# Attention score maxima from four of six bf16 products, computed as pairs of 64-row matmuls in quads

### What is the reference?

```python
# B = 4 sequences of 512 tokens, 256 channels, 16 heads of 16, context of 128 channels
q, k, v    = heads(x @ Wq + bq), heads(x @ Wk + bk), heads(x @ Wv + bv)      # x is layer-normed
att        = where(causal, q @ k.T * scale, -inf)
y          = softmax(att) @ v
qc, kc, vc = heads(x @ Wcq + bcq), heads(ctx @ Wck + bck), heads(ctx @ Wcv + bcv)
y          = y + softmax(qc @ kc.T * scale) @ vc                             # not masked
x          = x + tanh(g_xattn) * (y @ Wp + bp)
x          = x + tanh(g_ffn) * moe(layernorm(x))      # 1 shared expert, 8 routed, top 2
```

### What does the change do?

The maxima are taken from the scores of four slots (64 rows) in place of six (96 rows). A step is now a quad: for two heads, the causal scores from rows 0 to 63 and the unmasked ones from rows 64 to 127, issued one behind the other, each into banks of its own. The 128x128 mask matmul becomes two of 64 rows, with 128 and 64 columns. All eight quads of a unit stand between key score 0 and key score 1, where a max step stood before; the max step between key scores 2 and 3 is gone. VectorE still does 16 reductions of the same widths, now unmasked and causal in turn. A quad waits until both reductions of the quad before it have ended. The stack's slots lie in another order for this, the unmasked query stack reaching over all 128 rows with zeros in some, and twelve small memsets on GpSimd, one behind each of the first twelve splits, replace two large ones.

```diff
 def quad_max(u, r, n):                                       # VectorE
+    qt, pair = a_quad(n)                                     # qt = 3 - n // 2, pair = n % 2
+    dve.wait_ge(a_cross, 8 * u + n + 1)
+    dve.tensor_reduce(maxes[:, r, 1, 2 * pair:2 * pair + 2, qt], ps[:, A_BANK + 2:A_BANK + 4, :], AX,
+                      ALU.max).then_inc(a_maxed, 1)
+    dve.wait_ge(a_self, 8 * u + n + 1)
+    dve.tensor_reduce(maxes[:, r, 0, 2 * pair:2 * pair + 2, qt], ps[:, A_BANK:A_BANK + 2, 0:P * qt + P], AX,
+                      ALU.max).then_inc(a_maxed, 1)
...
+def score_quad(u, g, n):                                     # TensorE
+    qt, pair = a_quad(n)
+    keys = P * qt + P
+    pe.wait_ge(a_maxed, AMAX0 + 16 * u + 2 * n)
     for s in range(2):
+        h, own, cross = 2 * pair + s, ps[:, A_BANK + s], ps[:, A_BANK + 2 + s]
+        tok = slice(P * qt, P * qt + P)
+        pe.matmul(own[:, 0:keys], stk[main_rows(0), g, 0, h, tok], stk[main_rows(0), g, 1, h, 0:keys],
+                  start=True, stop=False)
+        mm = pe.matmul(cross, stk[main_rows(1), g, 2, h, tok], stk[main_rows(1), g, 3, h], start=True, stop=True)
+        if s:
+            mm.then_inc(a_cross, 1)
+        pe.matmul(own[:, keys - P:keys], ident_b[0:HALF], causal_b[0:HALF], start=False, stop=False)
+        mm = pe.matmul(own[:, keys - HALF:keys], lower_b[:], causal_b[0:HALF, 0:HALF], start=False, stop=True)
+    mm.then_inc(a_self, 1)
...
-    pe.matmul(ps[:, bank, q0:SEQ], stk[0:STACKED, g, 2 * y + 1, h, P * j:P * j + P],
-              stk[0:STACKED, g, 2 * y, h, q0:SEQ], start=True, stop=True).then_inc(b_scores, 1)
+    pe.matmul(ps[:, bank, q0:SEQ], stk[stack_rows(y), g, 2 * y + 1, h, P * j:P * j + P],   # 98 rows causal,
+              stk[stack_rows(y), g, 2 * y, h, q0:SEQ], start=True, stop=True).then_inc(b_scores, 1)  # 128 not
...
         key_scores(b, g, v, 0)
-            score_unit(G * b + g + 2, ahead_b, ahead_g, 2 * v)
+            score_quad(G * b + g + 2, ahead_g, v)
         key_scores(b, g, v, 1)
...
         key_scores(b, g, v, 2)
-            score_unit(G * b + g + 2, ahead_b, ahead_g, 2 * v + 1)
         key_scores(b, g, v, 3)
...
-for half in range(2):                                        # GpSimd, before the first split
-    pool.memset(key_ones(half), ONE_PAIR).then_inc(ones_rows, 1)
...
+    if s < len(FILLS):                                       # GpSimd, behind split s, 12 fills
+        (lo, hi), g, t, value = FILLS[s]
+        pool.wait_ge(split_low, s + 1)
+        pool.memset(stk_words[lo:hi, g, t], value).then_inc(ones_rows, 1)
+        pool.wait_ge(ones_rows, s + 1)
```

More of the change, by code:

```diff
@@ L40 @@
 SLOTS = 6
-ROWS = HD * SLOTS
-STACKED = ROWS + 2
+HALF = P // 2
+MAIN = 4 * HD
+MAX_AT = (HD * SLOTS, HALF // 2)
 SCALE = float(HD) ** -0.5
@@ L88, in build @@
         causal_b = sb("causal_b", [P, P], BF16)
+        lower_b = sb("lower_b", [HALF, P], BF16)
         before = sb("before", [P, P])
@@ L122, in build @@
         ONE_PAIR = float(np.uint32(0x3F803F80).view(np.float32))
-        stk_pairs = arena[ROWS:STACKED, 0:G * 4 * G * SEQ // 2].rearrange("p (s y t w) -> p s y t w", s=G, y=2, t=2)
-        def key_ones(half):
-            return stk_pairs[:, 2 * half:2 * half + 2, :, 1].rearrange("p s y w -> p (s y) w")
+        stk_words = arena[:, 0:G * 4 * G * SEQ // 2].rearrange("p (s t w) -> p s t w", s=G, t=4)
+        FILLS = [((MAX_AT[0], MAX_AT[0] + 2), g, 1, ONE_PAIR) for g in range(G)]
+        FILLS += [((MAX_AT[1], HALF), g, 3, ONE_PAIR) for g in range(G)]
+        FILLS += [((MAX_AT[1], HALF), g, 2, 0.0) for g in range(G)]
         prob_words = cut(4 * G * SEQ)
@@ L249, in build @@
         max_in = [sem(f"max_in{g}") for g in range(G)]
-        a_scores = sem("a_scores")
+        a_cross, a_self = sem("a_cross"), sem("a_self")
         a_maxed, AMAX0 = ahead("a_maxed", 2)
@@ L303, in parts_written, with stack_rows, main_rows, unit_ahead @@
             return 16 * len(range(r, splits, SPLIT_RING))
+        def stack_rows(y):
+            return slice(0, P) if y else slice(0, MAX_AT[0] + 2)
+        def main_rows(y):
+            return slice(HALF, P) if y else slice(0, MAIN)
         def part(t, p):
             return p if t % 2 == 0 else 2 - p
-        def units_ahead(b, i):
-            return (2 * i, 2 * i + 1) if b >= BATCH - 2 and i < 8 else ()
+        def unit_ahead(b, i):
+            return b >= BATCH - 2 and i < 8
         def key_tile(v):
@@ L322, in b_bank, with a_quad @@
             return B_BANK + h % 2, 2
[L324 to L328, removed]
+        def a_quad(n):
+            return QT - 1 - n // 2, n % 2
         JOBS = [("max", 0), ("prev", "y"), ("prev", "yt0"), ("prev", "yt1"), ("prev", "z0"), ("y", 0, 1), ("prev", "z1"),
@@ L359, in _ @@
             sp.sem_inc(mrow_out, MROW0)
+            PAIRS = (((0, 0, 0), (2 * HD, 1, 0), (4 * HD, 0, 2)), ((0, 1, 1), (2 * HD, 1, 1), (4 * HD, 0, 2)))
             def load_stack(b, g, types=range(4)):
                 for t in types:
[L363 to L371, removed]
+                    for n, (at, start, step) in enumerate(PAIRS[t % 2]):
+                        row = at if t < 2 else (HALF + at if n < 2 else 0)
+                        dst = stk[row:row + 2 * HD, g, t].rearrange("p h q -> p (h q)")
+                        src = stacks[b, t, start, :, G * g:G * g + G].rearrange("d h q -> d (h q)").unsqueeze(1)
+                        if step:
+                            src = stacks[b, t, start::step, :, G * g:G * g + G].rearrange("s d h q -> d s (h q)")
+                        else:
+                            src = src.to_broadcast([HD, 2, G * SEQ])
+                        sp.dma_start(dst, src).then_inc(stack_in[g], 16)
             def max_rows_out(u, r):
@@ L382, in max_rows_in @@
                 for y in range(2):
-                    sp.dma_start(stk[ROWS:STACKED, g, 2 * y].rearrange("o h (t q) -> o (h t) q", t=QT),
+                    sp.dma_start(stk[MAX_AT[y]:MAX_AT[y] + 2, g, 2 * y].rearrange("o h (t q) -> o (h t) q", t=QT),
                                  maxrows[u, y].rearrange("c s q -> s c q")).then_inc(max_in[g], 16)
@@ L399, in _ @@
                     if (b, n) == (BATCH - 1, 5):
+                        sp.wait_ge(ones_rows, len(FILLS))
                         max_rows_in(0, 0)
@@ L676, in projections_batch @@
                         middle_rows(0, 0)
-                    for k in units_ahead(b, i):
-                        unit_max(b - 2, b - 2, k)
+                    if unit_ahead(b, i):
+                        quad_max(b - 2, b - 2, i)
                     bank = ps[:, MM_BANK + (len(OUTPUTS) * b + i) % MM_RING]
@@ L706, in first_stats, with quad_max @@
                     dve.bn_aggr(mv[:, n], stats[:, n]).then_inc(aggr_done, 1)
[L708 to L713, removed]
+            def quad_max(u, r, n):
+                qt, pair = a_quad(n)
[4 more added lines that the diff above has]
+                dve.tensor_reduce(maxes[:, r, 0, 2 * pair:2 * pair + 2, qt], ps[:, A_BANK:A_BANK + 2, 0:P * qt + P], AX,
                                   ALU.max).then_inc(a_maxed, 1)
@@ L768, in attention_batch @@
                         if not (last and g >= 2):
-                            unit_max(G * b + g + 2, g % 2, 2 * v)
-                            unit_max(G * b + g + 2, g % 2, 2 * v + 1)
+                            quad_max(G * b + g + 2, g % 2, v)
                         if v == 1 and not (last and g == G - 1):
@@ L929, in _ @@
                 pool.tensor_scalar(dst[:], src[:], 1.0, None, ALU.mult).then_inc(consts_ready, 1)
+            pool.memset(lower_b[:], 0.0).then_inc(consts_ready, 1)
+            pool.wait_ge(consts_ready, 12)
+            pool.tensor_copy(lower_b[:, HALF:P], ident[0:HALF, 0:HALF]).then_inc(consts_ready, 1)
             pool.iota(pad[:, DM:DM + 1].bitcast(I32), pattern=[[0, 1]], base=TOK, channel_multiplier=1).then_inc(pad_ready, 1)
@@ L948, in _ @@
             pool.wait_ge(rstd_step, 2)
-            for half in range(2):
-                pool.memset(key_ones(half), ONE_PAIR).then_inc(ones_rows, 1)
-                pool.wait_ge(ones_rows, half + 1)
             for s in range(NSPLIT * BATCH):
@@ L963, in _ @@
                 pool.tensor_tensor(low, rest[:, s % REST_RING], parts[:, r, 1], ALU.subtract).then_inc(split_low, 1)
-            pool.wait_ge(ones_rows, 2)
+                if s < len(FILLS):
[3 more added lines that the diff above has]
+                    pool.wait_ge(ones_rows, s + 1)
             pool.wait_ge(mm_done, BATCH * len(OUTPUTS))
@@ L1087, in _ @@
                 pe.sem_inc(s, n)
-            pe.wait_ge(consts_ready, 11)
+            pe.wait_ge(consts_ready, 13)
             def to_columns(b, k):
@@ L1148, in projections_batch @@
                     mm.then_inc(mm_done, 1)
[L1149 to L1158, removed]
-                for s in range(2):
[L1160 to L1165, removed]
+                    if unit_ahead(b, i):
```

(12 more changed lines are left out.)

### What does the profiler show before the change?

One profiled execution on the slowest core, in us unless ns is written; L12 is line 12 of the kernel. 1 busy time (PEld: TensorE's weight loads), 2 busy tenths in 40 slices (PEclk: granted clock), 3 DMA queues, 4 the chain that ended last, 5 costly groups with the idle time before them and its releaser, 6 DMA issues. The chain is left out here.

```text
span 852.2 us, 13620 instructions
## 1 busy us (share of the span) xinstructions
PE 790.0 (93%) x4108; PEld 407.0 (48%) x4109; DVE 443.1 (52%) x653; ACT 408.6 (48%) x847; POOL 235.3 (28%) x269
## 2 busy tenths in 40 slices
PE   1988979999999999999999989999899999999993
PEld 0544442333343433434353336656566666665662
DVE  4567876777768776887767113553222222222220
ACT  1342426777767666667767862222233333333331
POOL 5563441211113120221212220056222222222222
PEclk9998998999999998999999999999999999999998
DMA  8277376332323434223340105885223233222221
GB/s 239 96 188 215 121 187 164 96 86 71 83 53 94 121 96 101 60 71 89 89 101 3 58 1 173 283 277 190 89 35 48 44 43 47 46 43 45 48 43 18
DMA packets 62448, 84.23 MB, mean 99 GB/s; under 512 B 8512, under 2 KB 49216, under 8 KB 62400
## 3 DMA queue, kind: packets, MB, share of 16 engines
q1 hardware_dynamic: 51712, 70.23, 29.7%
q0 software_dynamic: 7152, 9.34, 6.8%
q10 hardware_dynamic: 3536, 4.08, 1.6%
HBM read 51.96 MB, written 31.66 MB: 98 GB/s over the span
## 5 line engine op out<-in xcount | busy, mean ns | idle before, releaser
L713 DVE TENSOR_REDUCE maxes<-ps 128x2 f32<-128x1024 f32 (+3 forms) x256 | 255.4, 1022 | 93.1 <-PE ps L1164 60.7
L541 ACT ACTIVATE arena<-ps 128x512 f32<-128x512 f32 (+3 forms) x512 | 252.0, 520 | 107.8 <-PE ps L1176 92.6
L1317 PE MATMUL ps<-arena 128*128 (+1 forms) x440 | 206.8, 593 | 0.0
L1176 PE MATMUL ps<-arena 98*128 98x512 bf16 (+3 forms) x512 | 171.2, 350 | 14.1 <-ACT arena L541 6.9
L1161 PE MATMUL ps<-arena 96*128 96x512 bf16 (+3 forms) x512 | 142.7, 349 | 3.5 <-DVE maxes L713 2.3
L1176 PEld LDWEIGHTS ps<-arena 98*128 98x128 bf16 x512 | 48.5, 98 | 158.5 <-ACT arena L541 131.5
L873 DVE SCALAR_TENSOR_TENSOR arena<-arena,ps 128x512 f32<-128x512 f32 x55 | 37.8, 687 | 161.2 <-ACT arena L606 161.2
L1190 PE MATMUL ps<-arena 128*32 128x512 f32 (+3 forms) x1024 | 116.1, 525 | 2.6 <-issue 1.2
L1070 POOL DMA_INDIRECT out<-arena x39 | 60.6, 1553 | 179.8 <-ACT arena L617 176.8
L1317 PEld LDWEIGHTS ps<-arena 128*128 128x128 f32 x440 | 78.4, 190 | 57.0 <-issue 54.1
L1331 PE MATMUL ps<-arena 128*128 (+1 forms) x440 | 104.2, 380 | 0.8 <-ACT arena L611 0.8
(11 more groups left out here) (132 smaller groups left out, 641.1 us busy)
## 6 DMA issues: line engine op xcount, KB each, us to landing
stacks<-arena SPq DMA_DIRECT2D x32, 384.0 KB, 2.6
arena<-stacks SPq DMA_DIRECT2D x64, 192.0 KB, 3.5
arena<-in_We SPq DMA_DIRECT2D x24, 512.0 KB, 5.6
arena<-stacks SPq DMA_DIRECT2D x64, 128.0 KB, 3.5
arena<-routed_rows SPq DMA_DIRECT2D x39, 129.0 KB, 2.1
arena<-stacks SPq DMA_DIRECT2D x64, 64.0 KB, 3.7
routed_rows<-pad SPq DMA_DIRECT2D x9, 387.0 KB, 4.6
xall<-in_x SPq DMA_DIRECT2D x4, 512.0 KB, 9.0
```

The lines of the kernel that those rows point to most:

```text
L541: act.activation(prob[:, v % 4, h, q0:SEQ], ps[:, b_bank(b, g, h)[0], q0:SEQ], ACT.Exp, scale=SCALE).then_inc(exp_done, 1)
L713: dve.tensor_reduce(maxes[:, r, y, 2 * pair:2 * pair + 2, qt], ps[:, slot:slot + 2, 0:keys], AX, ALU.max).then_inc(a_maxed, 1)
L1176: pe.matmul(ps[:, bank, q0:SEQ], stk[0:STACKED, g, 2 * y + 1, h, P * j:P * j + P], stk[0:STACKED, g, 2 * y, h, q0:SEQ], start=True, stop=T ...
L1317: mm = pe.matmul(ps[:, 1 + 2 * m + r % 2], xT[:, r % 2, k], w13[:, e, m, k], start=k == 0, stop=k == KT - 1)
```

### What were the times without the change?

| | before |
|---|---|
| median of 3 runs | 855.55 us (854.07 to 858.92) |
| profiled execution: its own time, span | 854.23 us, 852.2 us |
| TensorE / VectorE / ScalarE / GpSimd busy | 790.0 / 443.1 / 408.6 / 235.3 us |
| TensorE / VectorE / ScalarE busy in 250 to 300 us | 48.89 / 39.63 / 36.69 us |
| max reductions (line 713) | 255.4 us busy, 93.1 us idle before them |
| exponentials (line 541) | 252.0 us busy, 107.8 us idle before them |
| granted TensorE clock, mean | 0.983 |

### Faster or slower?

The kernel now needs 1.2% more time.

The changed kernel takes 867.47 us (865.58 to 868.7) against 857.23 us of the kernel before in the same rounds: a ratio of 1.0122, with a 95% interval of 1.0081 to 1.0162. It is slower by 1.2%. The granted TensorE clock was 0.984 on average in the profiled execution, 0.983 before, so the clock isn't the cause.

A forecast was written before the change was run, and what follows sets the result against it. No engine was full: VectorE paced a unit's first half, TensorE and ScalarE the second. Units of 23.3 us against 24.2 gave 13 us at best, half lasting; projection savings and fills about cancelled: 848 us, range 829 to 870.

The forecast's parts named there:

- the row halves work side by side: In the attention's quads, matmuls on the two row halves of TensorE overlap; a quad takes at most 0.6 us, eight about 4.0.
- the pairs save TensorE 2.6 us in each of 14 units, 36 us in all: In the attention, max steps fall from some 6.6 us of TensorE a unit to about 4.0; not expected to count in full.
- VectorE would idle 0.9 us ahead of each quad: In the attention, each quad waits for VectorE to finish the one before; a unit takes 23.3 us against 24.2.
- the second half of a unit would get shorter: In the attention, the half of a unit where TensorE and ScalarE pace shortens; the first lengthens to 12.8 us from about 11.
- the twelve memsets cost GpSimd about what two units of maxima save in the projections: In the projections, two units of maxima save TensorE up to 5 us; the twelve fills cost GpSimd about as much.
- The way to a slower kernel that was named: Row halves don't overlap, a quad takes 0.35 us more, VectorE waits, units last 25.5 to 26 us: about 875 us; slower 0.30.

### Why was the prediction wrong?

The kernel was forecast at 848 us, faster, in a range of 829 to 870, against 855.55 before (857.23 in the rounds of the result); it took 867.47 us, 1.2% more. The time lies in the range, but on the other side of no change, where the forecast had put a chance of 0.30.

**The main cause.** All four max scores of a key tile now stand at one place, between the first two key scores, and wait for both reductions of the tile before. That alone, put into the kernel before with its 96-row matmuls, made it 878.3 us, 2.9% slower than before (1.9% to 3.9%), and its attention 403.7 us in place of 379.8, at the same mean clock. The 64-row pairs, which save TensorE work, brought the attention only 8 us back, to 395.7. Part of what they save goes into the changes between 64-row matmuls and larger ones, each of which takes 0.10 us of TensorE.

**That the row halves work side by side** was right. In the trace the causal and the unmasked score of the first head of a quad start in the same 0.01 us, those of the second mostly within 0.03 to 0.08 us.

**That the pairs save TensorE 2.6 us in each of 14 units, 36 us in all,** counted the columns alone, and this term was wrong by more than half. There are two changes of row count in each of eight key tiles: 16 x 0.10 = 1.6 us a unit, some 22 us of the 36. That such changes aren't free was shown in the kernel before: with 64 rows in one of its two max steps, and the same columns, order and waits, it took 874.3 us, 1.9% more, partly by a lower granted clock (0.80 and 0.86 in two stretches of 50 us where it had been 0.93 and 1.00); at full clock a unit got 0.8 us longer. With 64 rows in both steps it took 902.8 us, and a unit at full clock got 1.5 us longer. The page "TensorEngine Tiling (Array Packing)" of the Trainium skill says under Key Properties that a change of tiling mode drains TensorE. The trace agrees in that time is lost at each change, and has the price: 0.09 to 0.11 us above the columns, against 0 to 0.015 between matmuls of 96, 98 and 128 rows. The prediction had read from eight values matmuls in four column groups that parts of the array work side by side; it didn't ask what stood at their edge. In the kernel before, a 384-column key score ahead of them has 0.25 us to their start, 0.09 more than its columns take:

```profile
263.04 0.33 PE L1176 MATMUL ps<-arena 98*128 98x384 bf16 x1
263.29 1.06 PE L1190 MATMUL ps<-arena 128*32 128x512 f32 x8
```

**That VectorE would idle 0.9 us ahead of each quad, so that a unit takes 16.1 + 8 x 0.9 = 23.3 us against 24.2,** is the step that failed. The idle time is there, 34.5 us ahead of 47 unmasked reductions between 250 and 400 us, 0.73 us each, and none ahead of the causal ones:

```profile
L722 DVE TENSOR_REDUCE maxes<-ps 128x2 f32<-128x1024 f32 x47 | 57.6, 1225 | 34.5 <-PE ps L1179 32.1 <-DVE arena L744 1.1 <-DVE mrow L731 0.9
L725 DVE TENSOR_REDUCE maxes<-ps 128x2 f32<-128x1024 f32 x12 | 14.6, 1216 | 0.0
L725 DVE TENSOR_REDUCE maxes<-ps 128x2 f32<-128x768 f32 x12 | 11.4, 950 | 0.0
L725 DVE TENSOR_REDUCE maxes<-ps 128x2 f32<-128x512 f32 x12 | 8.2, 682 | 0.0
L725 DVE TENSOR_REDUCE maxes<-ps 128x2 f32<-128x256 f32 x10 | 4.2, 417 | 0.0
```

But the sum compares two different things. The same rows of the kernel before have 99.7 us of reductions and 34.6 us of idle time ahead of them in 150 us, 16.1 and 5.6 us a unit: 21.7, not 24.2. The other 2.5 us are VectorE's other work (sums, normalisations), which the sum for the new kernel put at nothing. With it that sum is 25.8 us, longer than before, or somewhat less where such work falls into the idle time. The changed kernel shows 96.0 us of reductions and 34.5 us of idle time in the same 150 us, 16.3 and 5.9 us a unit, and its 14 units last 25.5 us on average from first key score to first key score, 24.4 before. So VectorE stands idle ahead of its reductions about as long as before, and no time was won there.

The sum also took TensorE for ready whenever VectorE was. Only in the second and third of the eight key tiles of a unit does the quad start at once (0.05 us) when the second reduction ends. In most others it starts 0.3 to 0.6 us later, because it stands behind key score 0, which waits for an exponential. That loop, key score to exponential to key score through two banks, got longer. Key score 1 now comes 0.8 to 1.3 us after key score 0 in the first seven tiles of a unit, 0.5 to 1.0 before, since the whole quad, its two changes and in some tiles the wait for VectorE lie between them. ScalarE's idle time ahead of the exponentials went from 107.8 to 127.5 us, while its work stayed the same.

How much of it is which was measured. With the reductions cut to half of their keys, which takes the wait for VectorE away, the attention fell from 395.7 to 389.1 us, while the kernel before went from 379.8 to 379.1: about 6 us are the wait. With the quads ahead of key score 0 it took 392.7, not clearly less (a kernel with the same attention as before differed from it by 2.6 us); they met a busy VectorE more often (39.2 us of waits for it in 290, against 14.1). With both edits it fell to 371.2 us, 7.9 us below the kernel before with half reductions, and the kernel took 836.1 us. So the pairs do save time once neither the place nor VectorE holds them, and either cure alone runs into the other cause.

**That the second half of a unit would get shorter,** where TensorE and ScalarE pace, did not hold. In units at full clock the first four key tiles went from 11.9 to 13.1 us, as forecast (from 11 to 12.8), and the last four from 11.2 to 11.4, where 2.7 us less follow from the forecast. Only the seventh tile got shorter, by 0.3 us. The third to the sixth, where ScalarE is fullest, got longer by 0.2 to 0.3 us each, and the second, where the quad waits for VectorE, by 0.6: nothing of TensorE's saved time helps there if key score 1 is late.

**That the twelve memsets cost GpSimd about what two units of maxima save in the projections** missed the larger effect. From the first projection to the first key score the kernel takes 107.0 us, 106.3 before, so nothing is won there, as forecast. But the two memsets that went had held VectorE up at the start: the first projection matmul starts at 14.6 us in place of 21.0. With small memsets alone, the kernel before ran 0.3% faster (ratio 0.9943 to 0.9995), so without this gain the change would look worse.

**The way to a slower kernel that was named,** the halves not overlapping, was not the one, and its 875 us lay outside the stated range. The wait for VectorE was in that sentence, and it did count; the place, and the price of changing the row count, were in no sentence.

What stays open: the parts don't add up (one place and both waits +24 us, columns -36, changes +22 by TensorE's own time, against +16 measured), presumably because the engines hide part of each. Of the changes alone in the kernel before, half of TensorE's time reached the end of a unit at full clock. How the loss in the kernel before splits between the one place and the waits wasn't measured.

### What carries over to other kernels?

When work moves in an in-order engine, ask for each neighbour what now comes later, and who is fed by it: here the saved columns were TensorE's, and the late key score was ScalarE's. Packing two small matmuls side by side pays by its columns less a tenth of a microsecond at each edge where the row count changes, so it should help to put packed matmuls next to one another and not one pair between full ones (no run here tried it). A sum of one engine's work and gaps is a lower bound of the new kernel, and only if it has all of that engine's work; set it against the same sum of the old one, not against its measured time.

### What did the runs show of the hardware?

**Matmuls of 64 rows and of more than 64 don't follow one another without a gap.** Above the time of the columns (512 take 0.213 us at full clock) the second starts 0.09 to 0.11 us later, in either direction, in the changed kernel as in those with 64-row max steps; between 96, 98 and 128 rows it is 0 to 0.015 us. Ahead of the values matmuls in four column groups, too, most key scores have 0.09 to 0.11 us more than their columns take.

**Memsets on GpSimd held instructions of VectorE.** The start of both kernels, the one before first (normalisations on line 665 and 675, memset on line 950):

```profile
9.31 7.92 DVE L665 TENSOR_SCALAR arena<-xall,mv,rstd 128x256 f32<-128x256 f32 x4 [1.52 <-POOL rstd L944]
9.34 7.11 POOL L950 MEMSET arena<- 2x4096 f32 x2
```

```profile
9.43 1.38 DVE L675 TENSOR_SCALAR arena<-xall,mv,rstd 128x256 f32<-128x256 f32 x4 [1.52 <-POOL rstd L958]
```

The four instructions take 1.38 us alone and 7.92 us beside two memsets of two partitions. The first two took 3.68 us each, beside memsets of 3.51 and 3.54 us that started with them; the last two, with no memset beside them, took 0.40 us each. With small memsets at a later place, the kernel before took 1.38 us for the four as well. The page "GPSIMD Engine Reference" of the Trainium skill says under Specifications that GpSimd shares its SBUF interfaces with VectorE, and names contention with VectorE instructions in a 2-port mode or with two SBUF inputs. The trace agrees in that a VectorE instruction was held for the whole of a memset; this one has one SBUF tensor input, and no run here shows whether it ran in a 2-port mode.

**Kernels with 64-row max steps between full matmuls were granted less clock.** In the stretches of 120 to 170 and 330 to 380 us the mean grant was 0.93 and 1.00 in the kernel before, 0.80 and 0.86 with 64 rows in one of its two max steps, and 0.76 and 0.76 with 64 rows in both: TensorE ran at 1.2 of its 2.4 GHz for part of them. It was shown busy for 43.1 and 49.1 us of these in the kernel before, 44.3 and 48.0, and 44.6 and 48.2 in the other two, so its busy time doesn't tell them apart. Why the clock fell is not shown.
